# Channel mix by token rows: second product and gate without transposes, tanh for the sigmoid, SiLU in one activation

## What was changed

The receptance product and the second product take the tokens' tiles as the stationary operand and the weights as the moving one, so that their results have tokens on the partitions; the transposes behind them are left out. The sigmoid becomes a tanh, by sigmoid(z) = (1 + tanh(z/2))/2, with the 1 and the 1/2 folded into VectorE operations. The gate becomes one SiLU on ScalarE, and GpSimd's products are left out. For the last block, (tanh + 1) * gate is formed ahead of the second product, and gated_rest stands ahead of both halves. The other lists keep their order.

```diff
 # GpSimd
-            def gate_times(b):
-                pool.wait_ge(s["gate_sigmoid"], b + 1)
-                nc.gpsimd.tensor_tensor(gate[:, tls(b), :], gate[:, tls(b), :], moe[:, tls(b), :],
-                                        ALU.mult).then_inc(s["gate_ready"], 1)
...
             for t in range(3, 11):
                 gather(t)
-            gate_times(0)
             for t in range(11, 16):
                 gather(t)
-            for b in range(1, 4):
-                gate_times(b)
 # TensorE
-                nc.tensor.matmul(bank[5][:, :], weight("ffn_wr"), mixed[:, b % 2, 1, :], start=True,
-                                 stop=True).then_inc(s["ffn_r_done"], 1)
+                for t in range(CHUNK):
+                    last = nc.tensor.matmul(bank[5][:, t * P:(t + 1) * P], mixed[:, b % 2, 1, t * P:(t + 1) * P],
+                                            weight("ffn_wr"), start=True, stop=True)
+                last.then_inc(s["ffn_r_done"], 1)
...
-                    last = nc.tensor.matmul(bank[OUT_BANK[b]][:, :], weight("ffn_wv", c), hid[:, b % 2, c, :],
-                                            start=(c == 0), stop=(c == HC - 1))
+                    for t in range(CHUNK):
+                        last = nc.tensor.matmul(bank[OUT_BANK[b]][:, t * P:(t + 1) * P],
+                                                hid[:, b % 2, c, t * P:(t + 1) * P], weight("ffn_wv", c),
+                                                start=(c == 0 and t == 0), stop=(c == HC - 1 and t == CHUNK - 1))
...
+            def last_out():
+
+                pe.wait_ge(s["hidden_ready"], E * HC)
                 for c in range(HC):
                     square_arrived(BLOCKS - 1, c)
+                    for t in range(CHUNK):
+                        i, at = t // 2, t % 2 * P
+                        product = nc.tensor.matmul(bank[i][:, at:at + P],
+                                                   hid[:, (BLOCKS - 1) % 2, c, t * P:(t + 1) * P], weight("ffn_wv", c),
+                                                   start=(c == 0 and at == 0), stop=(c == HC - 1 and at > 0))
+                        if c == HC - 1 and at:
+                            product.then_inc(s["last_out_done"], 1)
...
-            ffn_turn(0)
...
-            ffn_out(2, s["s_ready"], 1)
-            ffn_turn(1)
+            ffn_out(2, s["ffn_gated"], 1)
             ffn_hidden(3, 2)
-            ffn_turn(2)
             ffn_hidden(3, 3)
             ffn_gate(3, s["rf_ready"], 3)
-            last_out(0)
-            last_out(1)
-            last_turn(0)
-            last_turn(1)
+            last_out()
 # ScalarE
-                nc.scalar.activation(rfT[:, b % 2, :], bank[5][:, :], ACT.Sigmoid).then_inc(s["rf_ready"], 1)
+                nc.scalar.activation(rf_tanh[:, b % 2, :, :], bank[5][:, :].rearrange("p (t d) -> p t d", d=D), ACT.Tanh,
+                                     scale=0.5).then_inc(s["rf_ready"], 1)
...
-                nc.scalar.activation(gate[:, tls(b), :], moe[:, tls(b), :], ACT.Sigmoid).then_inc(s["gate_sigmoid"], 1)
+                nc.scalar.activation(gate[:, tls(b), :], moe[:, tls(b), :], ACT.Silu).then_inc(s["gate_ready"], 1)
...
-            nc.scalar.preload_act_table_set("sigmoid_and_others")
+            nc.scalar.preload_act_table_set("silu_and_others")
 # VectorE
-                nc.vector.tensor_tensor(gatedT[:, b % 2, :], bank[OUT_BANK[b]][:, :], rfT[:, b % 2, :],
-                                        ALU.mult).then_inc(s["ffn_gated"], 1)
+                nc.vector.scalar_tensor_tensor(out=gated[:, b % 2, :, :], in0=rf_tanh[:, b % 2, :, :], scalar=1.0,
+                                               in1=bank[OUT_BANK[b]][:, :].rearrange("p (t d) -> p t d", d=D), op0=ALU.add,
+                                               op1=ALU.mult).then_inc(s["ffn_gated"], 1)
...
-                nc.vector.tensor_tensor(x2[:, tls(b), :], bank[OUT_BANK[b]][:, :].rearrange("p (t d) -> p t d", d=D),
-                                        x2[:, tls(b), :], ALU.add).then_inc(s["s_ready"], 1)
+                nc.vector.scalar_tensor_tensor(out=x2[:, tls(b), :], in0=gated[:, b % 2, :, :], scalar=0.5,
+                                               in1=x2[:, tls(b), :], op0=ALU.mult, op1=ALU.add).then_inc(s["s_ready"], 1)
...
+            def last_factors():
+
+                b = BLOCKS - 1
                 dve.wait_ge(s["rf_ready"], BLOCKS)
+                dve.wait_ge(s["gate_ready"], BLOCKS)
+                nc.vector.scalar_tensor_tensor(out=gated[:, b % 2, :, :], in0=rf_tanh[:, b % 2, :, :], scalar=1.0,
+                                               in1=gate[:, tls(b), :], op0=ALU.add, op1=ALU.mult).then_inc(
+                                                   s["last_factor"], 1)
...
+            def last_gated(i):
+                dve.wait_ge(s["last_out_done"], i + 1)
+                dve.wait_ge(s["last_factor"], 1)
+                q, tiles = (BLOCKS - 1) % 2, slice(i * CHUNK // 2, (i + 1) * CHUNK // 2)
+                nc.vector.scalar_tensor_tensor(out=gated[:, q, tiles, :],
+                                               in0=bank[i][:, 0:NB // 2].rearrange("p (t d) -> p t d", d=D), scalar=0.5,
+                                               in1=gated[:, q, tiles, :], op0=ALU.mult, op1=ALU.mult).then_inc(
+                                                   s["last_gated"], 1)
...
+                dve.wait_ge(s["last_gated"], i + 1)
                 dve.wait_ge(s["rest_ready"], 1)
-                nc.vector.tensor_tensor(x_sb[:, tiles, :], bank[i][:, 0:NB // 2].rearrange("p (t d) -> p t d", d=D),
-                                        gate[:, tiles, :], ALU.mult).then_inc(s["last_gate"], 1)
-                dve.wait_ge(s["last_gate"], i + 1)
-                nc.vector.tensor_tensor(x_sb[:, tiles, :], x_sb[:, tiles, :], x2[:, tiles, :],
+                nc.vector.tensor_tensor(x_sb[:, half_tiles(i), :], gated[:, q, tiles, :], x2[:, half_tiles(i), :],
                                         ALU.add).then_inc(s["last_ready"], 1)
...
             finish(1)
             finish(2)
+            gated_rest()
+            last_factors()
             last_gated(0)
-            gated_rest()
             last_gated(1)
             last_finish(0)
             last_finish(1)
```

More of the change, by code:

```diff
@@ L52 @@
 gathered0 gathered1 gathered2 gathered3
-ffn_hidden_done ffn_relu_ready ffn_hidden_ready ffn_square_ready ffn_r_done rf_ready ffn_out_done ffn_gated ffn_turned s_ready
-last_out_done last_gated last_turned rest_gated rest_ready last_gate last_ready
-gate_sigmoid gate_ready s_gated out_ready out_stored
+ffn_hidden_done ffn_relu_ready ffn_hidden_ready ffn_square_ready ffn_r_done rf_ready ffn_out_done ffn_gated s_ready
+last_out_done last_factor rest_gated rest_ready last_gated last_ready
+gate_ready s_gated out_ready out_stored
 """.split()
@@ L172, in build @@
         x2 = xn
-        rfT = rT[:, 0:2 * NB].rearrange("p (i n) -> p i n", i=2)
+        rf_tanh = rT[:, 0:2 * NB].rearrange("p (i t d) -> p i t d", i=2, d=D)
         hid = sb("hid", [P, 2, HC, NB])
@@ L177, in build @@
         yT = over_outT[:, :, 0:CAPACITY]
-        gatedT = sb("gatedT", [P, 2, NB])
+        gated = sb("gated", [P, 2, CHUNK, D])
         moe = sb("moe", [P, TILES, D])
@@ L200, in blk @@
             return slice(b * NB, (b + 1) * NB)
-        def half(i):
-            return slice(i * NB // 2, (i + 1) * NB // 2)
         def half_tiles(i):
@@ L906, in ffn_square_act, with ffn_tanh @@
                 nc.scalar.activation(hid[:, b % 2, c, :], hid[:, b % 2, c, :], ACT.Square).then_inc(s["ffn_square_ready"], 1)
-            def ffn_sigmoid(b):
+            def ffn_tanh(b):
                 act.wait_ge(s["ffn_r_done"], b + 1)
@@ L913, in ffn_sigmoid, with gate_silu @@
                     act.wait_ge(s["ffn_gated"], b - 1)
-                nc.scalar.activation(rfT[:, b % 2, :], bank[5][:, :], ACT.Sigmoid).then_inc(s["rf_ready"], 1)
-            def gate_sigmoid(b):
+                nc.scalar.activation(rf_tanh[:, b % 2, :, :], bank[5][:, :].rearrange("p (t d) -> p t d", d=D), ACT.Tanh,
+                                     scale=0.5).then_inc(s["rf_ready"], 1)
+            def gate_silu(b):
                 act.wait_ge(gathered[b], 16 * CHUNK)
@@ L1027, in _ @@
             expert_bias(6)
-            ffn_sigmoid(0)
+            ffn_tanh(0)
             expert_rows(6)
@@ L1037, in _ @@
             ffn_relu(0, 2)
-            ffn_sigmoid(1)
+            ffn_tanh(1)
             ffn_relu(0, 3)
@@ L1050, in _ @@
             ffn_relu(2, 0)
-            gate_sigmoid(0)
+            gate_silu(0)
             ffn_relu(2, 1)
@@ L1054, in _ @@
             ffn_square_act(2, 1)
-            ffn_sigmoid(2)
+            ffn_tanh(2)
             ffn_relu(2, 3)
             ffn_square_act(2, 3)
-            gate_sigmoid(1)
+            gate_silu(1)
             ffn_relu(3, 0)
@@ L1061, in _ @@
             ffn_square_act(3, 1)
-            gate_sigmoid(2)
+            gate_silu(2)
```

(36 more changed lines are left out.)

## The computation

```python
xn = _layernorm(x)
# s: RWKV block on xn; its second half, the channel mix, is
h = layer_norm(x, ln_ffn_g, ln_ffn_b)          # x: xn plus the attention part
sx = time_shift(h)
kf = jnp.square(jax.nn.relu((h * ffn_mix_k + sx * (1.0 - ffn_mix_k)) @ ffn_wk))   # 128 -> 512
rf = jax.nn.sigmoid((h * ffn_mix_r + sx * (1.0 - ffn_mix_r)) @ ffn_wr)            # 128 -> 128
s = x + rf * (kf @ ffn_wv)                                                        # 512 -> 128
# g: 8 experts with 160 places each, and an overflow network for the tokens left over
g = _silu(_L0_ffn_ref(xn, ...))
out = x_in + s * g
```

## The kernel as it stood

| | before |
| --- | --- |
| time, median of 3 runs | 141.57 us (140.86 to 142.45) |
| profiled execution | 141.55 us |
| its span | 139.5 us |
| mean granted TensorE clock | 0.936 |
| busy: TensorE, VectorE, ScalarE, GpSimd | 116.0, 113.1, 92.2, 70.3 us |
| VectorE finishes of three blocks (L1339 and L1342 for blocks 0 to 2) | first start 120.71, last end 133.58 us |
| last VectorE operation | ends at 137.24 us |

### One profiled run, no edit

How to read it: one execution, slowest core, us unless ns; L and a number is a source line. 1 busy time by engine, 2 the same in 40 slices (tenths; PEclk the granted TensorE clock), 3 DMA queues, 4 the chain that set the end, 5 groups by cost and what they waited for, 6 DMA issues and landing times. The chain is left out here.

```text
span 139.5 us, 1931 instructions
## 1 busy us (share of the span) xinstructions
PE 116.0 (83%) x536; PEld 81.8 (59%) x536; DVE 113.1 (81%) x248; ACT 92.2 (66%) x181; POOL 70.3 (50%) x75
## 2 busy tenths in 40 slices
PE   5959994999999994399999673999999999999030
PEld 5947843445486542374998563898866664477010
DVE  1899999999629999965699999899987951971993
ACT  3578939877999895087968675298799593363000
POOL 5699930267878881012040340043638887889500
PEclk9999999999999999658999999599999999999855
DMA  3899910001100001500216543200002111030042
GB/s 101 255 288 360 322 27 0 0 19 38 55 32 21 13 17 33 157 0 0 74 59 217 151 148 129 75 24 26 24 24 61 34 31 32 6 94 8 0 150 75
DMA packets 15097, 11.08 MB, mean 79 GB/s; under 512 B 1292, under 2 KB 13606, under 8 KB 14960
## 3 DMA queue, kind: packets, MB, share of 16 engines
q1 hardware_dynamic: 14064, 9.67, 22.5%
q0 software_dynamic: 1024, 1.30, 3.5%
HBM read 8.36 MB, written 3.41 MB: 84 GB/s over the span
## 5 line engine op out<-in xcount | busy, mean ns | idle before, releaser
L329 POOL DMA_INDIRECT slot_rows<-xn,slot x16 | 19.2, 1202 | 6.6 <-issue 4.6
L315 POOL TENSOR_TENSOR diff<-hT 128x512 f32<-128x512 f32 x8 | 9.6, 1204 | 23.6 <-ACT hT L891 16.1
L294 POOL TENSOR_TENSOR rstd<-var_eps,minus_half 128x4 f32<-128x4 f32 x12 | 14.1, 1198 | 14.0 <-DVE var_eps L1248 11.7
L350 POOL DMA_INDIRECT moe<-y_rows,slot x16 | 17.5, 1096 | 6.1 <-issue 4.3
L1093 DVE SCALAR_TENSOR_TENSOR mixed<-diff,par,hT 128x512 f32<-128x512 f32 x20 | 17.1, 911 | 0.0
L484 PE MATMUL bank<-hid,wts 128*128 128x512 f32 x32 | 15.4, 626 | 0.0
L451 PE MATMUL bank<-act_a,w_a 128*128 128x512 f32 x28 | 14.7, 525 | 0.0
L515 PE MATMUL bank<-xnT,w_sb 128*128 128x160 f32 x64 | 12.1, 317 | 0.0
L867 ACT ACTIVATE e_hid<-bank,par 128x160 f32<-128x160 f32 x32 | 11.0, 395 | 1.4 <-PE bank L524 0.9
L426 PE MATMUL bank<-mixed,wts 128*128 128x512 f32 x24 | 11.3, 599 | 0.0
L453 PE MATMUL bank<-act_a,w_b 128*128 128x512 f32 x28 | 11.1, 396 | 0.0
(11 more groups left out here) (136 smaller groups left out, 273.5 us busy)
## 6 DMA issues: line engine op xcount, KB each, us to landing
w_sb<-w_dram SPq DMA_DIRECT2D x16, 256.0 KB, 3.1
wts<-weights_dram SPq DMA_DIRECT2D x1, 1152.0 KB, 8.1
x_sb<-x_dram SPq DMA_DIRECT2D x3, 256.0 KB, 3.7
out_dram<-x_sb SPq DMA_DIRECT2D x3, 256.0 KB, 2.3
slot_rows<-zeros SPq DMA_DIRECT2D x1, 640.0 KB, 9.5
mixed<-slot_rows SPq DMA_DIRECT2D x1, 640.0 KB, 4.2
y_rows<-y_sb SPq DMA_DIRECT2D x8, 80.0 KB, 1.7
x_sb<-x_dram SPq DMA_DIRECT2D x2, 128.0 KB, 2.3
```

The source lines that it names most:

```text
L294: nc.gpsimd.tensor_tensor(rstd[:, n, tls(b)], var_eps[:, n, tls(b)], minus_half[:, :], ALU.pow).then_inc(done, 1)
L329: nc.gpsimd.indirect_dma_start(slot_rows, bass.IndirectOffsetOnAxis(ap=slot[:, t:t + 1], axis=0), xn[:, t, :], None, bounds_check=SLOTS - ...
L350: nc.gpsimd.indirect_dma_start(moe[:, t, :], None, y_rows, bass.IndirectOffsetOnAxis(ap=slot[:, t:t + 1], axis=0), bounds_check=SLOTS - 1, ...
```

## Forecast, written ahead of the run

GpSimd's queue was taken to set the end: last gather near 125.7, last SiLU near 127.75, then about 3.5 us of VectorE to 131.2 instead of 137.24. That 6.0 us gain gave 135.6 us, range 134.6 to 137.4.

## Timing with the edit

Run time went down by 3.3%.

| | before | after |
| --- | --- | --- |
| time, median | 141.22 us (140.73 to 142.45, 4 runs) | 136.69 us (135.95 to 138.15, 4 runs) |
| ratio, 95% interval | | 0.9672 (0.9627 to 0.9716) |
| profiled execution, its span | 141.55, 139.5 us | 138.15, 136.1 us |
| first gather starts | 103.04 us | 104.10 us |
| last gather ends | 127.23 us | 127.81 us |

The kernel is 4.5 us faster.

A forecast was written before the change was run, and what follows sets the result against it.

The forecast's parts named there:

- What sets the end: GpSimd's queue: End of kernel: sixteen gathers and the gate products in GpSimd's queue set the end; taking four products off gains 6.0 us.
- the product between the eleventh and the twelfth gather: GpSimd gate product of 1.28 us among the gathers; without it and its hand-over, gathers 12 to 16 move up some 1.5 us.
- the last gather's end, forecast near 125.7: End of the gather train on GpSimd: moves up from 127.23 to near 125.7, by some 1.5 us.
- From the last gate to the end, forecast 3.5 us: Kernel's end: three VectorE operations (0.68 us) and four halves (0.43 us), less some overlap, ending near 131.2.
- the combined operations, counted like plain ones: VectorE behind the gates: combined operations were assumed to cost what plain ones do, 0.68 us for 512 elements.
- From the last gather's end to the start of the last activation: Hand-over from last gather to ScalarE: 1.37 us, as before (127.23 to 128.60).
- TensorE should not take over: Second products: sixteen of 128 columns take 3.56 us against 3.62; the last ends near 127.5, before its factors are ready.
- The slower end that the prediction named: TensorE's second products at 2.02 us for four: 18 us more, about 151 us; slower by over 1% had chance 0.02.

## Afterwards

### Why the prediction was right

Its direction and its mechanism held, and the time lay 1.1 us over the forecast: 6.0 us had been forecast from the 141.57 us at hand, and 4.5 us were measured (141.22 to 136.69).

**What sets the end: GpSimd's queue.** Shown. The main cause of the gain is that the four gate products left GpSimd: with the SiLU gate alone and all transposes kept, the kernel took 135.38 us (ratio 0.9614, 0.9557 to 0.9672), as fast as with the whole change (136.69 us, ratio 0.9672, 0.9627 to 0.9716, the intervals overlap). With the token rows alone and the gate as before it took 143.63 us (141.07 to 144.64) against 141.34: no gain. With the gate alone, though, the chain of waits runs no longer through the gathers but through TensorE's second products and transposes and VectorE's list, while the last gate is ready at 127.77, just before VectorE comes to it at 127.91: GpSimd's queue set the end before, and with its products gone the next path is right behind it.

**What the gain is made of.** The prediction gave 1.5 us to the product between the eleventh and the twelfth gather, and the rest to the end of the kernel. Put back alone, a product there took the kernel from 136.69 to 137.59 us, which is within the noise, and held the gathers for 0.94 us by its rows. With three products put back behind the last gather instead, the kernel took 140.64 us (ratio 0.9878 against 0.9672 with the change, which is some 2.9 us), and the stretch from the last gather's end to VectorE's end was 9.80 us, against 5.84 with the change and 10.01 before. Of this the larger share is not the last gate's own delay: with products for blocks 1 and 2 alone the stretch was 8.59 us already. VectorE works through its list in order, the finishes of blocks 1 and 2 (four operations, 0.69 us each when nothing holds them up) stand ahead of the last block's, and they waited for gates that GpSimd formed, by the order of its list, only after its last gather. In the kernel before, they took 4.94 us of the tail (128.64 to 133.58), with the first of the four stretched to 2.88 us; with the change they ended at 129.00, before the last gate was ready at 129.97, much as the prediction had it. The third product lengthened the VectorE operation that ran beside it from 1.67 to 2.88 us.

The Trainium skill (SBUF — State Buffer, section "Who interferes with whom") says that a VectorE instruction with two SBUF inputs contends with a GpSimd instruction that reads SBUF. The trace agrees: the same VectorE product takes 0.68 us alone, 1.67 us beside two GpSimd products and 2.88 us beside three.

**The step that failed: the last gather's end, forecast near 125.7, was 127.81 us.** The train of gathers was to shrink by 1.5 us; it shrank by 0.48 us in the profiled execution (24.19 to 23.71) and by 0.84 in a second one (23.35). The 1.5 us were the product and its hand-over, but 0.30 us lie between any two gathers anyway: in the kernel before, 1.47 us lay between the two gathers around the product, so that it was worth 1.17 us there, and 0.94 us when one was put back. And the gathers, which the forecast took at their old length, got longer, 1139 ns in the mean against 1096 (0.7 us over sixteen). That VectorE's finishes now run beside them doesn't explain it: with the gate alone block 1's ran beside the last gather too (1.36 us, against 1.14 us with the change), and there the mean was 1086 ns and the train shrank by 1.31 us (24.19 to 22.88). One new thing in the token rows is that the update of x2 reads two operands from SBUF where one came from PSUM: a gather beside it took 1.20 us and, in the second trace, 1.23 us, against 1.00 in the kernel before; but with token rows and a GpSimd product among the gathers it took 1.00. Why the gathers are longer stays open. The remaining 1.06 us is a later start, 104.10 against 103.04: the store of the last expert rows, for which the first gather waits, landed 1.21 us later after its issue.

That start doesn't come with every execution. In the second trace of the same kernel the gathers began at 101.88 and the kernel took 135.43 us, next to the 135.6 forecast, but by luck: 1.16 us of it is a start earlier than the 103.04 that the forecast built on. From 103.04, the trains and tails of the two traces give a VectorE end of 132.1 to 132.6 us, where 131.2 was forecast, and that is about the 1.1 us by which the median, 136.69 us, lies above the forecast.

**From the last gate to the end, forecast 3.5 us:** 3.68 us measured in both traces (129.97 to 133.65, and 127.24 to 130.92); the combined operations, counted like plain ones, took 0.69 us as those did. From the last gather's end to the start of the last activation 1.37 us had been forecast, and 1.53 us were measured. SiLU took 0.63 us, as the sigmoid had. The Trainium skill (ScalarE: Activation LUTs, section "What ACT_TABLE_LOAD costs") says that an ACTIVATE takes the same time for every function; these two rows agree.

**TensorE should not take over.** Right: its last second product ended at 128.72 (127.08 in the second trace), forecast 127.5, while the factors that it is multiplied with were ready only at 132.13. Sixteen products of 128 columns took 3.74 us, forecast 3.56, and four of 512 had taken 3.60; the transposes left out had taken 0.60 us for each of the first three blocks. Neither showed in the time. The slower end that the prediction named, 2.02 us for four such products, appeared only where it had been before, ahead of the gathers (2.00 us for the attention product at 87.95). It is a matter of the clock: from 88.13 to 90.14 the granted clock was 0.50 in both kernels, the lower of TensorE's two levels (1.2 and 2.4 GHz), after the engine had waited for VectorE until 85.92 (86.11 before) and worked from there on; from 112 to 129 us, where second products ran, it was 1.00. The 151 us put on that case are not worked out from its 18 us, and no run shows them.

### What to carry to other kernels

Where an engine issues a train of gathers in order, whatever else stands in its queue holds up more than itself: here some 3 us of the 4.5 by the times, and 4 by the traces, came from products behind the train, because another engine's list had four operations waiting for them ahead of the last block's. Look for the first wait of the consuming engine, and ask what in its list could have been done while the producer was still busy. And test the halves of a change by themselves: the larger rewrite, by token rows, brought nothing that these runs can show (135.38 us without it, 136.69 with it).

### What the runs showed of the hardware

The 80 KB store of the last expert rows landed 1.64 to 1.65 us after its issue in four traces and after 2.85 to 3.57 us in four others, and the first gather, which waits for it, began later. In the four late ones, and in none of the others, one packet of instructions (0.02 MB, on a queue of its own) was moved within the store's time. All late ones are kernels with the token rows, whose TensorE has more instructions (632 matmul records against 536), but with them, too, the packet sometimes came after the store: the changed kernel took 135.43 us in such an execution, and 138.15 us in one where the two coincided. The Trainium skill (Runtime: NRT & Kernel Launch, section "Instruction fetch mechanics") says that a sequencer fetches blocks of 16 KiB on its own DMA queue and that the cost is mostly hidden; the packet's size agrees, and in these traces the store landed late wherever the two coincided. That the packet causes the delay is argued from eight traces and not shown, since it was not varied by itself.
